# Edge MLP of a graph network: edge weights in the scatter's one-hots, first-layer normalisation on ScalarE, another order of scatter and lookups

## The diff under test

Three things are moved. The edge weights are no longer multiplied into the messages by ScalarE: the scatter's one-hots carry them, made by VectorE in eight operations per visit instead of two, with ScalarE staging a step's weights in one small copy. The first layer's rows are scaled by ScalarE (eight copies from PSUM a step) instead of VectorE (two operations). In each step VectorE now makes the scatter one-hots before the lookup one-hots, and TensorE runs the scatter products before layer 1; ScalarE's stages are ordered anew too.

```diff
-    def vector(self, dve, first, at):
+    def vector(self, dve, first, at, weights=None):
...
             for h in range(2):
                 dve.wait_ge(self.product_done, v * S + (h * G + G))
-                dve.tensor_tensor(self.onehot[:, h * G:h * G + G, :], bcast(self.local[:, h * G:h * G + G], P),
-                                  bcast_mid(self.iota[:], G), ALU.is_equal).then_inc(self.onehot_ready, 1)
+                if weights is None:
+                    ins = dve.tensor_tensor(self.onehot[:, h * G:h * G + G, :], bcast(self.local[:, h * G:h * G + G], P),
+                                            bcast_mid(self.iota[:], G), ALU.is_equal)
+                else:
+                    for j in range(h * G, h * G + G):
+                        ins = dve.tensor_scalar(self.onehot[:, j, :], self.iota[:], self.local[:, j:j + 1],
+                                                weights[:, j:j + 1], ALU.is_equal, ALU.mult)
+                ins.then_inc(self.onehot_ready, 1)
...
-                def normal1(u, p):
+                def roots1(u, p):
                     for q in range(2):
                         g = u * 2 + q
                         dve.wait_ge(std1, g + 1)
+                        if not opening(u):
+                            dve.wait_ge(y_ready, g - 1)
                         dve.reciprocal(rstd[:, q, 0, :], std[:, q, 0, :]).then_inc(r1, 1)
-                        dve.wait_ge(r1, g + 1)
-                        if not opening(u):
-                            dve.wait_ge(t_ready, g - 1)
-                        dve.tensor_tensor(y[:, q, :, :], psU[:, q, :].rearrange("p (j f) -> p j f", j=G),
-                                          bcast(rstd[:, q, 0, :], C), ALU.mult).then_inc(y_ready, 1)
...
-                    if not opening(u):
-                        dve.wait_ge(weighted_ready, g - 1)
-                    dve.scalar_tensor_tensor(out=out[:, q, :, :], in0=y3[:, q, :, :], scalar=SLOPE,
-                                             in1=y3[:, q, :, :], op0=ALU.mult, op1=ALU.max).then_inc(out_ready, 1)
+                    if not peeled(u):
+                        dve.wait_ge(scatter.unit_done, u * 2)
+                    dve.scalar_tensor_tensor(out=msg[:, p, q * G:(q + 1) * G, :], in0=y3[:, q, :, :], scalar=SLOPE,
+                                             in1=y3[:, q, :, :], op0=ALU.mult, op1=ALU.max).then_inc(msg_ready, 1)
+
+                def sums(u, p):
+                    dve.wait_ge(weights_ready, u + 1)
+                    dve.sem_inc(weights_waited, 1)
+                    scatter.vector(dve, u * S, u * 4, weights[:, p, :])
...
-                skewed(dve, NS, (normal1, 1), (lambda u, p: lookup.vector(dve, u, p), 0),
+                skewed(dve, NS, (roots1, 1), (sums, 3), (lambda u, p: lookup.vector(dve, u, p), 0),
                        (lambda u, p: layer2(u, p, 0), 2), (lambda u, p: leaky1(u, p, 0), 1),
-                       (lambda u, p: layer2(u, p, 1), 2), (lambda u, p: leaky1(u, p, 1), 1),
-                       (lambda u, p: scatter.vector(dve, u * S, u * 4), 3))
+                       (lambda u, p: layer2(u, p, 1), 2), (lambda u, p: leaky1(u, p, 1), 1))
...
+                def normal1(u, p):
+                    for q in range(2):
+                        act.wait_ge(r1, u * 2 + q + 1)
+                        if not opening(u):
+                            act.wait_ge(t_ready, u * 2 + q - 1)
+                        for j in range(G):
+                            ins = act.activation(y[:, q, j, :], psU[:, q, j * C:(j + 1) * C], ACT.Copy,
+                                                 scale=rstd[:, q, 0, j:j + 1])
+                        ins.then_inc(y_ready, 1)
+
...
-                def weigh(u, p):
+                def stage_weights(u, p):
                     if not peeled(u):
                         act.wait_ge(scatter.unit_done, u * 2)
-                    for q in range(2):
-                        g = u * 2 + q
-                        act.wait_ge(out_ready, g + 1)
-                        for j in range(G):
-                            act.activation(weighted[:, p, q * G + j, :], out[:, q, j, :], ACT.Copy,
-                                           scale=z.one_w[:, bass.ds(g * G + j, 1), 1]).then_inc(weighted_each, 1)
-                        act.wait_ge(weighted_each, g * G + G)
-                        act.sem_inc(weighted_ready, 1)
+                    act.activation(weights[:, p, :], z.one_w[:, bass.ds(u * S, S), 1], ACT.Copy).then_inc(weights_ready, 1)
...
-                skewed(act, NS, (affine1, 1), (lambda u, p: root1(u, p, 0), 0), (lambda u, p: root2(u, p, 0), 1),
-                       (lambda u, p: root1(u, p, 1), 0), (lambda u, p: root2(u, p, 1), 1), (indices, -2), (weigh, 2))
+                skewed(act, NS, (normal1, 1), (stage_weights, 2), (indices, -2), (affine1, 1),
+                       (lambda u, p: root1(u, p, 0), 0), (lambda u, p: root2(u, p, 0), 1),
+                       (lambda u, p: root1(u, p, 1), 0), (lambda u, p: root2(u, p, 1), 1))
...
                 def sums(u, p):
-                    scatter.tensor(pe, u * S, u * 4, lambda j: weighted[:, p, j, :],
-                                   lambda j: pe.wait_ge(weighted_each, u * S + (j + 1)))
+                    def wait_row(j):
+                        if j % G == 0:
+                            pe.wait_ge(msg_ready, u * 2 + (j // G + 1))
+                    scatter.tensor(pe, u * S, u * 4, lambda j: msg[:, p, j, :], wait_row)
...
-                skewed(pe, NS, (turn, 1), (layer1, 0), (layer2, 1), (sums, 3))
+                skewed(pe, NS, (turn, 1), (sums, 3), (layer1, 0), (layer2, 1))
```

More of the change, by code:

```diff
@@ L886, in edge_mlp @@
         y3 = m.sb("y3", [P, 2, G, C])
-        out = m.sb("msg", [P, 2, G, C])
-        weighted = m.sb("msg_weighted", [P, 2, S, C])
+        msg = m.sb("msg", [P, 2, S, C])
+        weights, weights_waited = m.sb("weights", [P, 2, S]), m.sem("weights_waited")
         junk = m.sb("squares", [P, 2, G, C])
@@ L911, in edge_mlp @@
         var2, std2, r2, y2_ready, y3_ready = (m.sem(s) for s in ("var2_ready", "std2_ready", "r2_ready", "y2_ready", "y3_ready"))
-        weighted_each = m.sem("weighted_each")
-        out_ready, weighted_ready, cleared = m.sem("out_ready"), m.sem("weighted_ready"), m.sem("cleared")
+        msg_ready, weights_ready, cleared = m.sem("msg_ready"), m.sem("weights_ready"), m.sem("cleared")
         lookup = TargetOnehots(nc, z, m, table)
```

## What the kernel has to compute

```python
source, target = edge_index
ef = jnp.concatenate([x[source], x[target]], axis=1)
h = leaky_relu(layer_norm(ef @ w1 + b1, g1, be1), 0.2)
h = leaky_relu(layer_norm(h @ w2 + b2, g2, be2), 0.2)
h = h * edge_attr[:, None]
out = segment_sum(h, target, num_segments=N)
```

## Where the time went without the edit

| what | value |
|---|---|
| median time | 14508.95 us |
| span of the profiled execution | 14515.2 us |
| mean granted TensorE clock, whole span; from 400 to 2800 us | 0.712; 0.86 |
| 400 to 2800 us: TensorE busy | 1798 us |
| 400 to 2800 us: VectorE busy | 1745 us |
| 400 to 2800 us: ScalarE busy | 1494 us |
| 400 to 2800 us: GpSimd busy | 1240 us |
| VectorE normalisations (L972) there, two a step | 308 |
| visits there (one addition into the sums each, L403) | 191 |
| identity products of layer 1 (L1082) there | 620 in 296 us |
| transposes (L1073) there | 1240 in 200 us |
| VectorE tensor_scalar 128x128 f32 (L725, another stage) | 49 in 10.2 us |

### Its profile

The page is one execution under the profiler, slowest core; times in us unless marked ns, Lnnn a source line. Parts: engine busy times, 40 slices in busy tenths (PEclk is TensorE's granted clock), DMA queues, the critical chain, the costliest instruction groups (busy, mean ns, idle before and its releaser), DMA issues. The chain is left out here.

```text
span 14515.2 us, 254786 instructions
## 1 busy us (share of the span) xinstructions
PE 7937.3 (55%) x50903; PEld 6978.8 (48%) x51105; DVE 6874.2 (47%) x20379; ACT 4810.6 (33%) x17674; POOL 7843.0 (54%) x8160
## 2 busy tenths in 40 slices
PE   5777777773444444444448775666660366444443
PEld 4666666663443434443346664555550355433333
DVE  6777777773222222222238885555555644322222
ACT  4666666661000000000010006777770255322222
POOL 3555555555777767777740007777770000577776
PEclk8888888886666666666669996666665788666666
DMA  2111111111111121111121114444446244111112
GB/s 65 50 51 51 50 51 50 50 49 50 52 52 52 52 56 52 52 52 52 52 55 49 49 48 120 126 124 126 125 123 23 76 110 110 52 52 52 52 52 57
DMA packets 910726, 950.65 MB, mean 65 GB/s; under 512 B 388975, under 2 KB 650060, under 8 KB 910412
## 3 DMA queue, kind: packets, MB, share of 16 engines
q0 software_dynamic: 260128, 534.29, 13.5%
q1 hardware_dynamic: 650540, 415.73, 12.2%
HBM read 813.60 MB, written 135.81 MB: 65 GB/s over the span
## 5 line engine op out<-in xcount | busy, mean ns | idle before, releaser
L556 POOL DMA_INDIRECT sum_sage_rows<-tabH,sum_sage_index_stage x3232 | 3049.6, 944 | 1166.6 <-issue 996.8
L445 PE MATMUL sum_sage_acc<-sum_sage_rows,sum_sage_onehot 128*128 128x130 f32 (+1 forms) x8000 | 1705.3, 402 | 2351.7 <-DMA sum_sage_rows<-tabH,sum_sage_index_stage 2351.7
L445 PEld LDWEIGHTS sum_sage_acc<-sum_sage_rows,sum_sage_onehot 128*128 128x128 f32 x8000 | 1602.8, 307 | 2460.9 <-issue 2459.0
L926 POOL DMA_INDIRECT mlp_ga<-tabA,mlp_index_stage x1616 | 1620.1, 1003 | 1495.0 <-ACT mlp_index_stage L1015 1035.6
L556 POOL DMA_INDIRECT sum_gcn_rows<-tabX,sum_gcn_index_stage x1616 | 1532.2, 948 | 1550.3 <-SPq L542 1033.0
L1699 POOL DMA_INDIRECT sorted_edges<-sort_record,sort_rank x1616 | 1568.5, 971 | 575.3 <-issue 462.2
L416 DVE TENSOR_TENSOR sum_sage_onehot<-sum_sage_local_keys,sum_sage_iota_row 128x512 f32<-128x512 f32 x1000 | 678.6, 687 | 2232.9 <-PE sum_sage_acc L445 2216.7
L445 PE MATMUL sum_gcn_acc<-sum_gcn_rows_scaled,sum_gcn_onehot 128*128 128x128 f32 x4000 | 853.4, 403 | 1205.3 <-ACT sum_gcn_rows_scaled L578 1205.3
L445 PEld LDWEIGHTS sum_gcn_acc<-sum_gcn_rows_scaled,sum_gcn_onehot 128*128 128x128 f32 x4000 | 801.5, 307 | 1257.2 <-issue 1255.8
L578 ACT ACTIVATE sum_gcn_rows_scaled<-sum_gcn_rows,kept_one_w 128x128 f32<-128x128 f32 x1616 | 494.1, 388 | 1495.6 <-DMA sum_gcn_rows<-tabX,sum_gcn_index_stage 1495.6
L416 DVE TENSOR_TENSOR sum_gcn_onehot<-sum_gcn_local_keys,sum_gcn_iota_row 128x512 f32<-128x512 f32 x500 | 339.2, 687 | 1155.6 <-PE sum_gcn_acc L445 1148.5
(11 more groups left out here) (398 smaller groups left out, 15888.3 us busy)
## 6 DMA issues: line engine op xcount, KB each, us to landing
sum_attention_values<-sorted_edges SPq DMA_DIRECT2D x202, 512.0 KB
mlp_target_rows<-dst_row SPq DMA_DIRECT2D x202, 256.0 KB
sum_sage_rows<-tabH,sum_sage_index_stage POOLq DMA_INDIRECT x3232
query_sums_target_rows<-dst_row SPq DMA_DIRECT2D x202, 256.0 KB, 3.1
sort_target_rows<-dst_row SPq DMA_DIRECT2D x202, 256.0 KB
sort_source_rows<-src_row SPq DMA_DIRECT2D x202, 256.0 KB
sort_low_rows<-src_low_row SPq DMA_DIRECT2D x202, 256.0 KB
mlp_ga<-tabA,mlp_index_stage POOLq DMA_INDIRECT x1616
```

Of the source, the lines that this page charges most:

```text
L445: pe.matmul(self.acc[:, bank, 0:self.width], self.onehot[:, j, :], row(j), start=j == 0, stop=j == S - 1).then_inc(self.product_done, 1)
L556: pool.indirect_dma_start(data[:, q, j, 0:C], None, source, bass.IndirectOffsetOnAxis(ap=stage[:, q, j:j + 1], axis=0),).then_inc(landed[q ...
L926: pool.indirect_dma_start(ga[:, p, j, :], None, tabA, bass.IndirectOffsetOnAxis(ap=stage[:, p, j:j + 1], axis=0),).then_inc(landed[p], 16)
```

## Measured

New time over old: 1.089, so slower.

| | us | ratio to before, 95% interval |
|---|---|---|
| before, median of 3 | 14508.95 | |
| after, median of 3 (15790.79 to 15808.22) | 15797.21 | 1.089 (1.0865 to 1.0915) |
| span of the profiled execution after | 15795.5 | |

The change costs 1288 us. All of it lies in the edge MLP: the last message operation of VectorE starts at 3288 us before and at 4612 us after, 1324 us later, so the rest of the program took some 40 us less than before. From 600 to 3600 us the new kernel makes 136 steps (272 copies of `vT`, two a step), 22.1 us each, where the kernel before needs 15.6 us.

A forecast was written before the change was run, and what follows sets the result against it. The loop through ScalarE was to bound the edge MLP: 16.9 us a one-visit step, 18.2 with extra visits, 2.7 over 15.6, times 202 steps about 550 us more; 15060 us predicted, range 14680 to 15420.

The forecast's parts named there:

- That VectorE would gain: Edge MLP, VectorE: two normalisations of 0.69 us a step dropped, dearer one-hots added; net gain about 0.9 us a step.
- The eight narrow one-hots: Scatter on VectorE: eight per visit at 0.21 us each, 1.7 us instead of 1.3 us for the two replaced.
- That VectorE sets the pace of the old kernel: Edge MLP before the change: VectorE, busy 11.3 us a step, sets the pace of 15.6 us steps.
- nearly all its idle time is its own issue: VectorE before: idle 252 us before lookups and 169 us before scatter is own issue; only 75 and 70 us wait for TensorE.
- That the loop through ScalarE would set the pace: Edge MLP: ScalarE normalisation, transposes, scatter products, layer 1, roots; 16.9 us a one-visit step against 13.9; slower at chance 0.82.
- normalisation and second transposes: First two loop terms: ScalarE's eight scaled copies from PSUM 2.0 us, then second transposes 0.8 us.
- the gap: Loop term on TensorE between second transposes and scatter products: its issue gap, 1.0 us.
- the one-hots' extra cost: VectorE, scatter one-hots: at 1.24 visits a step the narrow ones cost 0.4 us a step more.
- only then come ScalarE's four square-root blocks: Last loop term on ScalarE: roots follow layer 1, take 5.6 us, then the next normalisation may start.
- The scatter products between transposes and layer 1: Loop term on TensorE: scatter products 3.0 us (576 us over 191 visits), ahead of layer 1.
- The clock: TensorE idles longer between bursts, which keeps its clock low; two scatter visits took 3.77 and 2.05 us.
- The way to a faster kernel that the prediction named: PSUM copies start every 0.16 us, TensorE stays fast: loop about 14 us, VectorE keeps the pace, 14330 us; faster at chance 0.14.

## Looking back

### Why the kernel became slower by more than twice what was predicted

**The main cause.** The new orders of the stages on three engines made the kernel 1288 us slower; the work that changed engines does not have to cost anything. With the weights left in the one-hots and the normalisation left on ScalarE, but the indices staged last on ScalarE, the scatter products first on TensorE and the scatter one-hots ahead of the wait for the square roots on VectorE, the kernel took 14404.3 us: 1393 us less than the changed one and 0.8% less than the one before (ratio 0.9923, 0.99 to 0.9946). A stage that waits holds back all that stand behind it in its engine's program. ScalarE stood 9.0 us a step (1223 us in 136 steps) at a 0.2 us copy that stages the gather indices and waits for layer 1. Its affine copies, the scaled and shifted copies of the transposed rows from which layer 2 gets its input, stood behind it: in one step their input was there at 1503.85 us and they started at 1513.25. The Trainium skill, "Trainium Architecture — The Big Picture", section "Inside one NeuronCore", says that each engine has its own instruction stream and that they synchronize only through semaphores. The trace agrees: the copies that had their input did not pass the staging that waited.

**That VectorE would gain: right in direction, too large.** The prediction gave VectorE a gain of 0.9 us a step. It got 0.3 us: busy time went from 1745 us / 154 = 11.3 to 1501 us / 136 = 11.0 us. The eight narrow one-hots took 2.14 us a visit, not 1.7. The gain was worth nothing here, since another loop had become longer than VectorE's program. That VectorE sets the pace of the old kernel was not tested by itself. It fits that one line moved on ScalarE there, which made VectorE wait 1.26 us a step for affine copies where it had waited for none, cost 1.4 us a step (290 us / 202). But "nearly all its idle time is its own issue" reads too much: it is 421 of 655 us.

**That the loop through ScalarE would set the pace: right, and so was the direction.** The prediction followed it through normalisation, transposes, scatter products, layer 1 and root blocks (ScalarE's squares and square root for one layer and half, four a step), and summed 16.9 us for a one-visit step. In the new kernel's trace such a step, from 1500.50 to 1521.83 us, took 21.3 us. Four terms together were 1.2 us too small, 12.5 for 11.3: normalisation and second transposes 3.35 us (1500.50 to 1503.85) for 2.8, the gap 1.5 for 1.0, the scatter products 3.8 for 3.0, layer 1 from there to its end at 1512.97 us 3.8 for 4.5. Two small slips in the arithmetic do not matter: 18.2 less 15.6 is 2.6 and gives 525 us, not 550; and the one-hots' extra cost comes to 0.5 us a step, which its gain of 0.9 us has, and not 0.4.

**The step that failed: "only then come ScalarE's four square-root blocks" at 5.6 us.** From the end of layer 1 to the next normalisation it was 8.9 us (1512.97 to 1521.83), 3.3 us more. Taken for all 202 steps, an estimate, that is 660 of the 737 us by which the time was missed. The prediction let the root blocks follow layer 1 at once and put the affine copies, the leaky operations and layer 2 at nothing. They were not hidden: the change had also put the index staging, which waits for layer 1, ahead of the affine copies on ScalarE, so that the whole second layer came after the first, and root blocks waited for it. With only the staging at the end of ScalarE's step the changed kernel took 15455 us, 342 us less; the same one-line order in the old kernel cost it 290 us. So the staging's place is about half of the 660 us. After that edit three steps took 6.0, 7.0 and 9.3 us from the first root block to the next normalisation, the last one with two lookup visits, where layer 2 came late behind the second visit's one-hots. The order stood in the diff and was not weighed.

**The scatter products between transposes and layer 1: right in kind, sized 1.3 us short.** The prediction put them at 3.0 us and a gap of 1.0; in the step above they took 3.8 and 1.5. With them first in TensorE's step the changed kernel took 15304 us, 494 us or 2.4 us a step less. That is less than their length; TensorE then waited 359 us of 2400 for the scatter one-hots.

**A third order was missed too.** VectorE waits for the square roots before it makes the scatter one-hots. In the changed kernel this is hidden behind the other waits. With the other two orders mended the kernel still took 15115 us, and TensorE waited 599 us of 2400 for those one-hots; turning the two stages on VectorE round brought it to 14404 us, 711 us less. The three edits one on top of the other give 1393 us; they shorten partly the same waits, so no order has a price of its own.

**The normalisation on ScalarE.** With it alone put back on VectorE the changed kernel took 15066 us, 731 us less. So in the new orders the move is dear, as the prediction's loop says, and without it 561 us of loss stay. In the old orders it is not: the kernel with all moved work was faster than before. The loss is thus the two together, and the orders are what has to go. What weights and normalisation are worth one by one there was not tried, nor was VectorE's order by itself.

**The clock.** The prediction expected TensorE to stay at its lower level more often. The granted clock of the stage fell from 0.86 to 0.71, and was 0.90 with the three orders mended. A scatter of 16 records took 3.77 us at a granted clock of 0.50 (1.2 GHz) in the old kernel and in the new one, and 2.05 us at 1.00 (2.4 GHz) in the old one; the mean record went from 366 to 401 ns. Ahead of the step's transposes the new kernel's TensorE had idled 2.98 us, and they too ran at 0.50. For about the same number of records a step TensorE was busy 11.7 us before (1798 / 154), 13.6 us after (1853 / 136) and 11.4 us with the orders mended (1805 / 158). If all of these 1.9 us lay on the path they would be some 390 us of the 1288, an upper estimate; how much did was not separated, and the waits that keep TensorE idle come from the orders.

**The way to a faster kernel that the prediction named** (copies from PSUM starting every 0.16 us) did not come: eight took 2.17 us, close to the 2.0 us of the sum.

### What to carry to other kernels

In a software pipeline over engines, write down for every stage in each engine's order what it waits for in this step, and ask which stages of other engines feed on the ones behind it; a 0.2 us copy that waits 9 us is as dear as what it blocks. In this kernel a stage that waits for the end of a step's work was cheap at the end of the step, and stages whose inputs are an old step's were cheap at its start, before any wait on a fresh result. When work moves between engines and the order changes in the same edit, time them apart: here the moved work in mended orders took 0.7% less than the kernel before, and the new orders beside the same work cost 9.7% of the better kernel's time.

### What the runs showed of the hardware

VectorE tensor_scalars of 128x128 f32 with both scalars read from SBUF took 0.27 us each one behind the other (eight in 2.14 us, the mean of one 0.35 us), where another stage's, with one scalar from SBUF and one constant, took 0.21 us each (49 in 10.2 us, the mean of one 0.28 us). The two differ in their operations as well (is_equal and mult, add and max), and no run tells these causes apart. Four of the first kind do the work of one 128x512 tensor_tensor of 0.69 us, two of which took 1.29 us, so the narrow form cost 0.85 us a visit more. The Trainium skill, "VectorE: DVE Perf Modes", section "The TRN2 errata — SBUF-src ops pay a fixed extra latency per instruction", states that many small tiles pay the latency each. The trace agrees in direction, with 1.07 us for four narrow ones against 0.65 us for a wide one, though they are different operations.

ScalarE's 128x128 copies with a scale from SBUF started every 0.26 us from PSUM (eight in 2.17 us, 0.38 us each) and every 0.30 us from SBUF (four in 1.28 us, 0.39 us each, in the kernel before).
